# Three float32 products in TensorE's wait before the second sequence's context transposes

## The edit

Three float32 products of the identity with itself (128 x 128, into a quarter of bank 3 of the shared PSUM tile) are issued at a new point `idle0.1` of TensorE's order, between `B.at1` and `B.ctxT0`. They wait for `s.qf_sb` to reach 2. Nobody reads their result. Unlike `warm`, which issues transposes, they are issued through `product`, as matmuls.

```diff
 TENSOR_ORDER = """
 ...
-A.xv0 B.qf0 A.x1T A.xv1 A.h0 A.h1 A.h2 A.h3 A.w2_0 A.w2_1 A.w2_2 A.w2_3 B.kv0 B.kv1 A.xv2 B.at0 B.at1 B.ctxT0 A.x2T B.ctxT1 B.atT
+A.xv0 B.qf0 A.x1T A.xv1 A.h0 A.h1 A.h2 A.h3 A.w2_0 A.w2_1 A.w2_2 A.w2_3 B.kv0 B.kv1 A.xv2 B.at0 B.at1 idle0.1 B.ctxT0 A.x2T B.ctxT1 B.atT
 ...
-IDLE = {"idle1.0": 2}
+IDLE = {"idle0.1": 3, "idle1.0": 2}
 ...
                         pe.wait_ge(half.pv_sb, 4)
-                    warm(times)
+                    if gap == "idle0.1":
+                        for _ in range(times):
+                            product(PM[:, 3, 0:P], [(ident[:], ident[:])])
+                    else:
+                        warm(times)
```

## The computation

```python
x = _layernorm(x + linear_attention_block(x))       # elu features, w_out, layernorm, gelu FFN, layernorm
x = _layernorm(x + cross_attention(x, ctx, ctx))    # 16 heads, two softmaxes: a1 - lam * a2, then RMS norm, Wp
x = _layernorm(x + ffn_block(x))                    # causal GQA with RoPE, then top-2 of 8 experts

# cross attention, the part around the change
q = (query @ Wq.T); k = (key_ @ Wk.T); v = (value @ Wv.T)
a1 = _sdpa(q1, k1, v); a2 = _sdpa(q2, k2, v)
```

## Where the time went without the edit

| what | value |
|---|---|
| median of 3 runs | 227.08 us (227.04 to 227.16) |
| profiled execution, its own time | 226.82 us |
| its span, slowest core (core 5) | 225.1 us |
| spans of cores 0 to 7 | 225.0, 224.9, 222.8, 224.3, 223.0, 225.1, 222.6, 224.5 us |
| mean granted TensorE clock of cores 0 to 7 | 0.988, 0.988, 0.996, 0.987, 0.996, 0.988, 0.994, 0.987 |
| busy, core 5 | TensorE 212.4 us (94%), VectorE 126.3 us (56%), ScalarE 97.8 us (43%), GpSimd 38.5 us (17%) |
| chain that ended last, by engine | PE 68%, issue 12%, DVE 10%, ACT 7% |

### One profiled run, no edit

The page is one execution under the profiler, slowest core; times in us unless marked ns, Lnnn a source line. Parts: engine busy times, 40 slices in busy tenths (PEclk is TensorE's granted clock), DMA queues, the critical chain, the costliest instruction groups (busy, mean ns, idle before and its releaser), DMA issues.

```text
span 225.1 us, 4117 instructions; the slowest of 8 cores (222.6 to 225.1 us)
## 1 busy us (share of the span) xinstructions
PE 212.4 (94%) x1605; PEld 173.6 (77%) x1605; DVE 126.3 (56%) x322; ACT 97.8 (43%) x228; POOL 38.5 (17%) x72
## 2 busy tenths in 40 slices
PE   6999999899999999799989899999999999999991
PEld 6776888888985777456547798787899999999980
DVE  1049551926669877997993564774452525253223
ACT  0735185036497797876898212393201011000000
POOL 8953020402001211212002322000200000000001
PEclk9999999969999999999999999999999999999998
DMA  6999630000567931600000702453700163351001
GB/s 130 262 316 294 175 91 3 1 0 22 131 209 266 293 133 17 262 3 1 3 1 0 281 1 86 197 194 100 268 1 0 26 256 135 147 210 69 3 0 41
DMA packets 9887, 26.05 MB, mean 116 GB/s; under 512 B 1870, under 2 KB 5906, under 8 KB 8332
## 3 DMA queue, kind: packets, MB, share of 16 engines
q1 hardware_dynamic: 9706, 25.40, 35.4%
q10 hardware_dynamic: 162, 0.39, 0.6%
HBM read 23.25 MB, written 0.23 MB: 104 GB/s over the span
## 4 chain that ended last, share of the span: by engine, by line
PE 68%; issue 12%; DVE 10%; ACT 7%; POOL 1%; POOLq 0%
PE psum L1185 33%; PE psum L1568 8%; PE psum L1436 5%; PE psum L1405 4%; PE psum L1358 3%; PE psum L1449 3%; ACT QS L738 3%; PE psum L1210 2%; DVE MX L973 2%; PE psum L1507 2%; PE psum L1194 2%; DVE sel L832 1%; PE psum L1486 1%; DVE SM L1075 1%; PE psum L1419 1%
## 5 line engine op out<-in xcount | busy, mean ns | idle before, releaser
L973 DVE TENSOR_REDUCE MX<-psum 112x1 f32<-112x375 f32 x64 | 33.2, 543 | 9.6 <-PE psum L1405 9.4
L760 ACT ACTIVATE TH<-psum 128x448 f32<-128x448 f32 x16 | 8.7, 543 | 55.6 <-PE psum L1185 55.6
L1157 DVE SCALAR_TENSOR_TENSOR HG<-TH,psum 128x448 f32<-128x448 f32 x16 | 9.9, 620 | 35.0 <-ACT TH L760 35.0
L1185 PE MATMUL psum<-H2T,FF_RAW 128*128 128x112 f32 (+1 forms) x192 | 28.0, 302 | 0.0
L1185 PEld LDWEIGHTS psum<-H2T,FF_RAW 128*128 128x128 f32 x192 | 26.9, 191 | 0.6 <-ACT H2T L803 0.3
L749 ACT ACTIVATE STAGE<-psum 125x448 f32<-125x448 f32 x48 | 23.7, 540 | 4.1 <-PE psum L1436 3.4
L1405 PE MATMUL psum<-KS,QS 128*112 128x376 f32 x64 | 22.9, 400 | 0.8 <-DVE MX L973 0.5
L1436 PE MATMUL psum<-QS,KS 128*125 128x448 f32 x48 | 17.6, 416 | 1.4 <-ACT QS L738 0.9
L1185 PE MATMUL psum<-H2T,LATE_RAW 128*128 128x112 f32 x128 | 15.5, 275 | 0.0
L1405 PEld LDWEIGHTS psum<-KS,QS 128*112 128x112 f32 x64 | 10.7, 176 | 6.0 <-DVE MX L973 3.4
L1185 PEld LDWEIGHTS psum<-H2T,LATE_RAW 128*128 128x128 f32 x128 | 15.2, 192 | 0.2
(11 more groups left out here) (212 smaller groups left out, 391.3 us busy)
## 6 DMA issues: line engine op xcount, KB each, us to landing
FF_RAW<-in_w13P SPq DMA_DIRECT2D x6, 1024.0 KB, 6.2
IN_RAW<-in_w13P SPq DMA_DIRECT2D x3, 1024.0 KB, 6.1
KS<-KHL SPq DMA_DIRECT2D x24, 94.0 KB, 2.3
LATE_RAW<-in_w13P SPq DMA_DIRECT2D x2, 1024.0 KB, 6.5
PD_RAW<-in_e_w2P SPq DMA_DIRECT2D x3, 512.0 KB, 7.0
KV_RAW<-in_e_w2P SPq DMA_DIRECT2D x3, 512.0 KB, 6.9
CTX_RAW<-in_e_w2P SPq DMA_DIRECT2D x3, 512.0 KB, 7.0
FF_RAW<-in_w1T SPq DMA_DIRECT2D x1, 1024.0 KB, 9.1
```

The source lines that it names most:

```text
L760: act.activation(TH[q % 2][:], PM[:, 2 * (q % 2), 0:EC * S], ACT.Tanh, scale=0.5).then_inc(tanh_sb, 1)
L973: dve.tensor_reduce(MX[:, G * g + j:G * g + j + 1], MB[u][c][h % 2][0:S, 0:SK], AX, ALU.max, negate=True).then_inc(mx, 1)
L1157: dve.scalar_tensor_tensor(HG[q % 2][:], TH[q % 2][:], 1.0, gate, ALU.add, ALU.mult).then_inc(hg_sb, 1)
L1185: ins = pe.matmul(o, l, r, start=(t == 0), stop=(t == len(parts) - 1))
```

## Measured

Faster: a run takes 0.62% less time than it did.

| what | before | after |
|---|---|---|
| median | 227.07 us (22 runs) | 225.53 us (22 runs) |
| ratio, 95% interval | | 0.9938 (0.9919 to 0.9956) |
| profiled execution, its own time | 226.82 us | 225.35 us |
| its slowest core's span | 225.1 us | 223.6 us |
| spans of cores 0 to 7 | 222.6 to 225.1 us | 222.9, 222.6, 223.6, 223.3, 222.7, 223.3, 222.7, 223.1 us |

A forecast was written before the change was run, and what follows sets the result against it. TensorE's instruction stream, and for a stretch its clock, was taken as the bound. Three products, about 0.45 us, fit the 0.58 us wait and prevent the 1.4 us fall: 227.1 - 1.4 = 225.7 us, range 225.3 to 227.2 us.

The forecast's parts named there:

- What the fall costs: TensorE from wait's end to stacked products: 6.22 us on core 5, 4.79 us on core 2, so about 1.4 us.
- Who falls: Behind TensorE's wait five of eight cores fall, the slowest included; one late core still falling keeps 227.1 us.
- What a product takes: Added products in TensorE's wait: 0.13 us per 112-column product, about 0.45 us for three, less than 0.58 us idle.
- Whether the transposes start on time: Behind TensorE's wait: the next transpose should start when it did, since VectorE's copy still ends last.
- Whether a late core stays behind: Core 5, already 0.94 us later than core 2 at the wait, stays behind it and ends at 225.7 us.
- The way to slower: At the wait: a late core still falls, products take 0.3 us each, overrun about 0.3 us: 227.4 us; slower 0.09.

## Review

### Why the prediction was right, and which term was off

The kernel went from 227.07 to 225.53 us because TensorE's clock no longer falls to 1.2 GHz behind its wait for the copy of the cross values. That is shown from both sides: with the new point and its wait but no products the kernel took 227.17 us and 34 of 72 cores fell; with the three products in the wait 4 of 168 did; with the same three products some 3 us later it took 227.71 us and 36 of 80 fell. The prediction had this mechanism, though no row of its own showed that added work holds the clock; of the terms of its sum it mis-sized what a product takes, and there it was luck that the time came out.

- **What the fall costs.** The prediction compared a core that fell with one that didn't over the same work, 6.22 against 4.79 us, and took 1.4 us for it. It held: after the change the late core 5 needs 4.79 us too, and the slowest span went from 225.1 to 223.6 us. The median fell by 1.54 us, a little more than one fall costs. Part of that may be that some runs before the change held a core with two: 18 of 376 cores have a mean clock of 0.984 or less, where one fall leaves 0.987 to 0.990, and the 14 runs with such a core have a median of 227.76 us against 226.87 us of the other 33.
- **Who falls.** It took from one execution that five of eight cores fall, the slowest among them. Over 47 runs of the kernel before, 195 of 376 cores fell, in each run at least one, and which ones changed from run to run; the slowest core was a fallen one in all 47. So the whole 1.4 us is earned only when falls get rare. With one product instead of three 21 of 80 cores fell and the kernel took 226.59 us (ratio 0.9986, 0.9969 to 1.0003), no clear gain: a single core that still falls keeps about the old time, as predicted. The Trainium skill (TensorE: Matmul & The Clock Gate, Part 1) has the chip's activity watch run on by itself, without restarting with a kernel; that would make the same program fall on one core and not on the next, which the runs show; that this is the reason no run here tests.
- **What a product takes. This term was mis-sized.** The prediction had 0.13 us for a product, by dividing a row of eight records by eight, and 0.45 us for three. But a float32 product leaves two matmul records (three products left six), so that row held four products. The start of six products to the start of the transposes behind them is 44.19 - 42.77 = 1.42 us, so one takes 0.24 us and three 0.71 us, more than the 0.58 us that the prediction allowed them. For the same reason the "sixteen small attention products" ahead of the wait are eight. It did no harm, because the room was mis-sized too, the other way: the profile's idle time of 0.58 us is counted from the modelled end of the last small product, while the next work can be issued earlier. From the first added product to the transposes there are 0.75 us with one product, with two and with three, so in all three cases it is the copy that the transposes wait for. That the two errors cancelled was luck.
- **Whether the transposes start on time.** They do: 2.26 us after the small attention products, 2.27 us before.
- **Whether a late core stays behind.** It was said that a core that is late at the wait stays late, which gave 225.7 us and not less. After the change the core that reaches the transposes at 43.17 us ends at 222.6 us, and one that reaches them at 44.01 us ends at 223.6 us. From the start of the small products to the end all eight take the same 181.7 to 181.9 us.
- **The way to slower,** an overrun of the wait with a fall on top, did not come. The overrun alone is real with more products: with six the transposes came 0.67 us late, every core needed 0.6 us more from there to its end, and the kernel took 226.46 us, against 225.94 us with two products on the same chip. It was still not slower than the kernel before (ratio 0.9975, 0.9949 to 1.0000), as only 4 of 72 cores fell.

What the prediction left out is that the clock can fall in another place. Of 21 runs after the change, four still have a fallen core, and they take 226.5 to 228.4 us. A profiled execution with two products showed such a fall at about 93.6 us, at the change from the first sequence's attention to the second's, with the wait at 43 us filled. That the four come from there is likely and not shown, as none of them was profiled; and the one of 228.4 us, whose fallen core ran some 3 us longer than the others, lost more than one fall costs; by what is open.

Open is how much of the wait may stay idle: 0.28 us of recorded idle time (one product) left half of the falls, 0.05 us (two products) left hardly any, and nothing between was run. Two of the three products would have been enough. Open is also why, with the same bare wait of 0.58 us, half of the cores keep their clock.

### What to carry to other kernels

Look at the granted clock by stretch and by core, not at busy time alone: TensorE was fully busy through the 3.4 us that cost 1.4 us. If some cores of the same program fall behind one wait and others don't, compare them over the same work; the difference is what a filled wait can give back, and on a kernel timed by its slowest core it is given back only when nearly every core keeps its clock. Fill the wait with work that ends when the wait does: too little (one product) keeps most of the loss, too much (six) is paid for almost in full. And before dividing a row of records by its count, find out how many records one product leaves: here it was two, and three products took 0.71 us instead of the expected 0.45.

### What the runs showed of the hardware

- Transposes in a wait held the clock as float32 products did: 2 of 64 cores fell with four transposes (225.66 us), 4 of 168 with three products (225.53 us), 34 of 72 with nothing.
- A wait of only 0.58 us was enough for a fall on half of the cores. It stood between eight products of 34 columns and a row of transposes, and in the twelve falls that the profiles of the bare wait show, the clock fell 0.9 to 1.5 us after the wait's end in eleven and 2.4 us after it in one, while the records show TensorE fully busy. Once down, the clock stayed at 0.50 for 3.4 us in each of them, and the stretch took 1.3 to 1.7 us longer than on a core that kept 1.00 in the same kernel.
- A float32 product of 128 x 128 by 128 columns appears as two matmul records and takes 0.23 to 0.24 us in a row of them (three in 46.42 - 45.73 = 0.69 us, six in 1.42 us); a transpose of the same shape appears as one record.
